# Four stages of a small transformer in one block, ordered by tiles of tokens

## Chip, cores and metric

One Trainium2 chip, all 8 NeuronCores. Each core runs the same program on its own sequence of 256 tokens. The time is the device time in microseconds (us) of the slowest core. Engines: PE is TensorE, DVE VectorE, ACT ScalarE, POOL GpSimd, SP the queue that issues the transfers.

## The reference, cut to what matters

```python
x = x + xattn(layernorm(x), ctx, ctx, L0 weights)        # 16 heads of 16, 256 context rows
x = x + stack(layernorm(x), ...)                         # 6 layers, below
x = x + xattn(layernorm(x), ctx, ctx, L1 weights)
x = x + ffn(layernorm(x), w_gate, w_up, w_down)          # 256 -> 768 -> 256, int32 / 127, silu
# one layer of the stack (16 heads of 64, windows of 64 with the window before):
#   x = x + Wo @ local_attention(rotary(l2norm(q)), rotary(l2norm(k)), v),  q, k, v = shift(x) @ Wqkv
#   x = x + W2 @ (a * gelu(gate)),  a, gate = layernorm(shift(x)) @ W1
# shift: the second half of the features comes from the token before
```

x and ctx are (8, 256, 256), one sequence for each core. A token in the cross attention needs all context rows but no other token of x. In the stack a tile of 128 tokens needs the last 64 keys and values and the last row of the tile before.

## The kernel before

The 256 tokens are two tiles of 128 rows (`TILES`). `transformer_kernel` (L1514) runs four blocks one after another, each with its own buffers and semaphores, closed by `nc.cleanup_on_exit()`: `attend_phase` (L864, first cross attention, names a_...), `stack_phase` (L98), `attend_phase` again (c_...), `ffn_phase` (L1375, f_...). All engines pass from one block to the next together.

Where accuracy asks for it a product in 32-bit floats is made of three fp32r products: each operand is split into a high part (`wh`, `xth`, made by a cast on ACT or POOL) and a low part (`wl`, `xtl`, a subtraction on DVE). That is so for the q, k, v projections of the stack (`project`, L253), for all products of the cross attentions but weighing the values, and for the FFN (`split3`, L1421). The rest is plain f32, of which a profile shows two entries a matmul.

`attend_phase` works on both tiles at once: turn context and rows (`ct`, `zt`), project k, q, v, turn the heads in pairs (`st`), then 8 groups of two heads. A group: scores of both tiles (PE L1024), maxima (DVE L1147), exponentials with their sum (ACT L1229), inverse of the sum (DVE L1152), normalising the probabilities (POOL L1296), turning them (PE L1035), copies out of PSUM (ACT L1237, DVE L1158), and every second group weighing the values (PE L1048). Then the output projection and one addition of both tiles (DVE L1167). In its free time POOL (`side.high`) and DVE (`side.low`) split weights that the next block needs: six units (1024 columns, 512 KB each) of layer 0 in the first attention, the FFN's in the second. The orders of all engines are written out by hand (`X_ORDERS`, L836).

`stack_phase` runs 6 layers times 2 tiles, 12 half-steps s (layer s // 2, tile s % 2). Each engine repeats one hand-written order (`PE_ORDER`, L60, and so on); an entry `what.idx.lag` means job idx of half-step n - lag in round n (`half_steps`, L85), so that up to three half-steps overlap. The chain of one: rows turned (`xt`, PE L338, its low part DVE L404), projections `qk` and `v` (PE L262 to L264), squares (ACT L596), rotary parts (DVE L417, L425) and their sum (POOL L704), inverse norms (POOL L709, L714), heads turned (`tr`), scores, masked maxima (DVE L457), exponentials (ACT L629), normalising (POOL L719), turning, weighing, output projection (`wo`, PE L326), addition (DVE L473), row shift by DMA, row statistics, inverse deviation (POOL), rows turned (`xnt`), hidden layer (PE L363), gelu (ACT), products (DVE), `w2` (PE L372), addition to y (DVE L537). The next layer's weight units pass through three slots of `raw`; ACT makes `wh` (L581) and DVE `wl` (L531).

`ffn_phase` takes both tiles at once, all matmuls 256 columns wide, and one store at the end (SP L1510).

## Time and profile before

| | us |
|---|---|
| median of 3 runs | 583.86 (582.75 to 597.16) |
| span of the profiled execution, slowest core | 566.0 (the 8 cores: 560.7 to 566.0) |
| busy in that span: PE, DVE, ACT, POOL | 475.6, 353.8, 366.6, 314.5 |
| mean granted TensorE clock of that core | 0.927 |
| first attention, stack, second attention, FFN (from the timeline) | 67.8, 417.8, 54.5, 25.9 |

The span is that of one execution, from the first to the last instruction of its slowest core; a run's time holds the launch as well. The total of the profiled execution by itself isn't given, so it is compared by its span. A matmul's duration is modelled and overlaps the next, so that the time from one start to the next is the better measure of its cost. The clock is given as a share of full speed, 1.0 being 2.4 GHz and 0.5 being 1.2 GHz.

### The profile page before, as it was taken

The numbers are of one execution on the slowest core, as the hardware profiler recorded it, in microseconds if no ns is written. First come the engines' busy times: TensorE is split into PE (matmuls) and PEld (weight loads), VectorE is DVE, ScalarE is ACT, GpSimd is POOL, SyncE is SP. The second block draws the span as 40 slices with busy tenths as digits, with TensorE's granted clock in tenths as the row PEclk, the third lists the DMA queues.
The fourth block names the chain that finished last, engine by engine and source line by source line (L and its number), as shares of the span: only waits on it lengthen the run. The fifth ranks groups of instructions, "written<-read, shape, count | busy, mean of one in ns | idle before, by whom it ended". The sixth has DMA issues, their size and how long they took to land. (4 is left out here: it accounts for less than half of the span.)

```text
span 566.0 us, 10741 instructions; the slowest of 8 cores (560.7 to 566.0 us)
## 1 busy us (share of the span) xinstructions
PE 475.6 (84%) x3512; PEld 375.0 (66%) x3512; DVE 353.8 (63%) x1123; ACT 366.6 (65%) x985; POOL 314.5 (56%) x353
## 2 busy tenths in 40 slices
PE   2887476989898998989899898989899885678757
PEld 2664355777776876777687677767677765566447
DVE  3586665668666686668756686667856622475623
ACT  3675038687785879678696878769696861267412
POOL 1286284786737686677747877474847521235500
PEclk9977877999899999999999999999999986867879
DMA  8600192004270142603352132703432000400000
GB/s 231 212 2 2 27 296 68 7 8 124 99 240 8 46 123 96 208 6 112 118 168 80 38 113 80 243 6 85 146 126 85 1 1 6 171 34 1 1 1 20
DMA packets 13759, 48.65 MB, mean 86 GB/s; under 512 B 1940, under 2 KB 5384, under 8 KB 12168
## 3 DMA queue, kind: packets, MB, share of 16 engines
q1 hardware_dynamic: 13704, 47.96, 26.6%
q8 instruction: 29, 0.48, 0.3%
q14 instruction: 26, 0.21, 0.1%
HBM read 46.91 MB, written 0.26 MB: 83 GB/s over the span
## 5 line engine op out<-in xcount | busy, mean ns | idle before, releaser
L629 ACT ACTIVATE probs<-probs,nbias,qsc 128x128 f32<-128x128 f32 x192 | 92.5, 485 | 19.5 <-DVE nbias L463 19.2
L719 POOL TENSOR_TENSOR probs<-probs,rinv 128x512 f32<-128x512 f32 x48 | 58.6, 1222 | 78.4 <-DVE rinv L469 78.4
L714 POOL TENSOR_TENSOR rn<-ssc,minus_half 128x8 f32<-128x8 f32 x48 | 79.6, 1658 | 4.0
L704 POOL TENSOR_TENSOR qk_tok<-qk_tok,rot_tmp 128x512 f32<-128x512 f32 x48 | 65.3, 1361 | 29.6 <-DVE rot_tmp L425 29.6
L262 PE MATMUL ps_mm<-wh,xth 128*128 128x512 f32 x144 | 64.7, 449 | 9.0 <-DVE wl L531 7.9
L363 PE MATMUL ps_mm<-xnT,w 128*128 128x128 f32 (+1 forms) x528 | 64.6, 284 | 3.9 <-DVE xnT L500 3.9
L363 PEld LDWEIGHTS ps_mm<-xnT,w 128*128 128x128 f32 (+1 forms) x528 | 62.7, 197 | 6.3 <-issue 6.3
L263 PE MATMUL ps_mm<-wl,xth 128*128 128x512 f32 x144 | 58.4, 406 | 0.0
L417 DVE TENSOR_TENSOR qk_tok<-ps_mm,rope 128x512 f32<-128x512 f32 x48 | 33.1, 690 | 40.0 <-issue 29.6
L264 PE MATMUL ps_mm<-wh,xtl 128*128 128x512 f32 x144 | 58.0, 403 | 0.0
L457 DVE CUSTOM_DVE_ANT_0 probs<-ps_sim,mask 128x128 f32<-128x128 f32 x192 | 44.3, 286 | 18.3 <-PE ps_sim L278 13.7
L326 PE MATMUL ps_wo<-wo,oT 128*128 128x256 f32 x192 | 49.5, 391 | 0.0
L596 ACT ACTIVATE squares<-ps_mm 128x512 f32<-128x512 f32 x48 | 28.7, 599 | 31.8 <-PE ps_mm L264 31.8
L531 DVE TENSOR_TENSOR wl<-raw,wh 128x1024 fp32r<-128x1024 f32 x33 | 44.9, 1359 | 0.0
L638 ACT COPY probsT<-ps_pt 128x512 f32<-128x512 f32 x48 | 27.7, 577 | 24.8 <-PE ps_pt L295 24.8
L262 PEld LDWEIGHTS ps_mm<-wh,xth 128*128 128x128 f32 x144 | 28.1, 195 | 16.4 <-ACT qT L618 9.0
L326 PEld LDWEIGHTS ps_wo<-wo,oT 128*128 128x128 f32 x192 | 34.9, 192 | 5.7 <-issue 1.0
L372 PE MATMUL ps_mm<-w,hid 128*128 128x256 f32 (+1 forms) x144 | 37.8, 396 | 0.2 <-DVE hid L509 0.2
L629 ACT ACTIVATION_READ_ACCUMULATOR probs<-probs,nbias,qsc 128x1 f32 x192 | 36.3, 189 | 0.0
L425 DVE TENSOR_TENSOR rot_tmp<-ps_mm,rope 128x256 f32<-128x256 f32 x96 | 35.8, 414 | 0.0
L581 ACT CAST wh<-raw 128x1024 fp32r<-128x1024 f32 x33 | 34.5, 1044 | 0.0
L350 PE MATMUL ps_mm<-ident,qk_tok 128*128 128x128 f32 x192 | 30.1, 280 | 5.2 <-DVE qk_tok L439 4.8
(230 smaller groups left out, 1115.5 us busy)
## 6 DMA issues: line engine op xcount, KB each, us to landing
raw<-in_stack_w SPq DMA_DIRECT2D x30, 512.0 KB, 4.3
...
```

Source lines behind the costliest of these rows:

```text
L262: pe.matmul(out[:], xth[:, k, tokens], wh[:, at, cols], start=k == 0, stop=False)
L263: pe.matmul(out[:], xth[:, k, tokens], wl[:, at, cols], start=False, stop=False)
L264: mm = pe.matmul(out[:], xtl[:, k, tokens], wh[:, at, cols], start=False, stop=k == KD - 1)
L326: mm = pe.matmul(ps_wo[:, 0:DIM], oT[:, s % 2, p, :], wo[:, p, :], start=p == 0, stop=p == PAIRS - 1)
L363: mm = pe.matmul(out[0:width, j * P:(j + 1) * P], w1[:, k, f, 0:width], xnT[:, k, :], start=k == 0, stop=k == KD - 1)
L372: mm = pe.matmul(out[:, 0:DIM], hid[0:rows, f, :], w2[0:rows, f, :], start=i == 0, stop=i == FT - 1)
L457: mm = ve.tensor_tensor_reduce(out=probs[:, qd, c, :], in0=ps_sim[h][:, j, :], in1=mask[:, tile(s), :], scale=1.0, scalar=-1.0e30, op0=ALU ...
L531: ve.tensor_tensor(wl[:, at, :], raw[:, n % RAW_SLOTS, :], wh[:, at, :].bitcast(F32), ALU.subtract).then_inc(w_ready, 1)
L629: mm = sc.activation(probs[:, qd, c, :], probs[:, qd, c, :], ACT.Exp, bias=nbias[:, qd, c:c + 1], scale=qsc[:, s % 2, 4 * qd + c:4 * qd + ...
L704: gp.tensor_tensor(qk_tok[:, idx, :], qk_tok[:, idx, :], rot_tmp[:, i % 2, :], ALU.add).then_inc(qk_rotated, 1)
L714: gp.tensor_tensor(rn[:, s % 2, which, heads], ssc[:, s % 2, which, heads], minus_half[:], ALU.pow).then_inc(rn_ready[which], 1)
L719: gp.tensor_tensor(probs[:, qd], probs[:, qd], rinv[:, qd, :].unsqueeze(2).broadcast_to([P, 4, P]), ALU.mult).then_inc(normed, 1)
```

## The change

All four stages become one block, `transformer_block`, with one set of buffers and semaphores and one written-out order for each engine from start to end. An entry is now `what.idx.s`, with s the half-step, the attention pass (0 to 3: tile 0 and 1 of the first, tile 0 and 1 of the second) or the tile. The beginning and end of TensorE's order, the beginning of POOL's and the whole of SP's, then the core of the code (helper functions and most buffers are left out):

```diff
+PE_ORDER = """
+    xzt.0.0 xct.0.0 xk.0.0 xq.0.0 xzt.0.1 xv.0.0 xstq.0.0 xstq.1.0 xstk.0.0 xstk.1.0 xstk.2.0 xs.0.0 xsm.2.0 xsm.3.0
+    xs.2.0 xq.0.1 xturn.0.0 xsm.6.0 xsm.7.0 xstk.3.0 xturn.1.0 xs.4.0 xsm.10.0 xweigh.0.0 xsm.11.0 xturn.2.0 xturn.3.0
+    xs.6.0 xweigh.1.0 xstq.0.1 xturn.4.0 xsm.14.0 xsm.15.0 xturn.5.0 xs.0.1 xstq.1.1 xturn.6.0 xweigh.2.0 xs.1.1
+    xturn.7.0 xweigh.3.0 xs.2.1 xturn.0.1 xwo.0.0 xs.3.1 xturn.1.1 xt.0.0 xs.4.1 xturn.2.1 xweigh.0.1 xs.5.1 xturn.3.1
+    qk.0.0 qk.1.0 qk.2.0 xs.6.1 xturn.4.1 xweigh.1.1 v.0.0 xs.7.1 xturn.5.1 tr.0.0 qk.3.0 xweigh.2.1 xturn.6.1 tr.1.0
+    tr.2.0 xturn.7.1 scores.0.0 xweigh.3.1 scores.1.0 xwo.0.1 v.1.0 tr.3.0 turn.0.0 scores.2.0 xt.0.1 weigh.0.0
+    scores.3.0 turn.1.0 qk.0.1 qk.1.1 qk.2.1 turn.2.0 weigh.1.0 qk.3.1 weigh.2.0 v.0.1 turn.3.0 wo.0.0 wo.1.0
+    weigh.3.0 tr.0.1 tr.1.1 wo.2.0 wo.3.0 scores.0.1 tr.2.1 tr.3.1 scores.1.1 scores.2.1 v.1.1 scores.3.1 xnt.0.0
...
+    wo.3.10 xstk.0.1 xstk.1.1 tr.0.11 tr.1.11 tr.2.11 tr.3.11 scores.0.11 xstk.2.1 xstk.3.1 scores.1.11 xnt.0.10
+    scores.2.11 hidden.0.10 turn.0.11 scores.3.11 hidden.1.10 hidden.2.10 turn.1.11 weigh.0.11 w2.0.10 turn.2.11
+    weigh.1.11 wo.0.11 wo.1.11 xzt.0.2 weigh.2.11 turn.3.11 xq.0.2 weigh.3.11 wo.2.11 wo.3.11 xstq.0.2 xs.0.2 xs.1.2
+    xstq.1.2 xnt.0.11 xs.2.2 xturn.0.2 hidden.0.11 hidden.1.11 xs.3.2 hidden.2.11 xturn.1.2 w2.0.11 xs.4.2 xweigh.0.2
+    xturn.2.2 xzt.0.3 xs.5.2 xturn.3.2 xq.0.3 xweigh.1.2 xs.6.2 xturn.4.2 xs.7.2 xturn.5.2 xstq.0.3 xstq.1.3 xturn.6.2
+    xweigh.2.2 xs.0.3 xsm.2.3 xsm.3.3 xturn.7.2 xs.2.3 xsm.6.3 xsm.7.3 xweigh.3.2 xturn.0.3 xturn.1.3 xwo.0.2 xs.4.3
+    xweigh.0.3 xturn.2.3 xsm.10.3 xsm.11.3 xturn.3.3 fzt.0.0 xs.6.3 xsm.14.3 xweigh.1.3 xsm.15.3 xturn.4.3 xturn.5.3
+    fgu.0.0 xweigh.2.3 xturn.6.3 fgu.1.0 xturn.7.3 fgu.2.0 xweigh.3.3 xwo.0.3 fdown.0.0 fzt.0.1 fgu.0.1 fgu.1.1
+    fgu.2.1 fdown.0.1
+"""
...
+POOL_ORDER = """
+    xdev.0.0 xzero.0.0 xdev.0.1 high.3.0 high.4.0 xnorm.0.0 xnorm.1.0 xnorm.2.0 xnorm.3.0 high.5.0 high.6.0 xnorm.4.0
+    xnorm.5.0 xnorm.6.0 xnorm.7.0 xnorm.0.1 xnorm.1.1 xdev.1.0 xnorm.2.1 high.7.0 xnorm.3.1 rope.0.0 xnorm.4.1
+    xnorm.5.1 high.8.0 rotate.0.0 rotate.1.0 normk.0.0 xnorm.6.1 rotate.2.0 xnorm.7.1 normq.0.0 rotate.3.0 normk.1.0
+    normalise.0.0 xdev.1.1 normq.1.0 normalise.1.0 normalise.2.0 normalise.3.0 rotate.0.1 rotate.1.1 normk.0.1
...
+SP_ORDER = """
+    x.0.0 x.0.1 ctx.0.0 ident.0.0 raw.0.0 raw.1.0 bias.0.0 raw.2.0 raw.3.0 raw.4.0 consts.0.0 raw.5.0 raw.6.0
+    load_w1.0.0 raw.7.0 raw.8.0 raw.9.0 raw.10.0 raw.11.0 load_wo.0.0 raw.12.0 raw.13.0 load_w2.0.0 bias.0.1 shift.0.0
+    raw.14.0 raw.15.0 raw.16.0 raw.17.0 raw.18.0 shift.0.1 raw.19.0 load_wo.1.0 load_w2.1.0 load_w1.1.0 shift.0.2
+    raw.20.0 raw.21.0 raw.22.0 shift.0.3 load_wo.2.0 load_w1.2.0 raw.23.0 raw.24.0 raw.25.0 load_w2.2.0 shift.0.4
+    raw.26.0 raw.27.0 raw.28.0 shift.0.5 load_wo.3.0 raw.29.0 raw.30.0 raw.31.0 load_w1.3.0 shift.0.6 load_w2.3.0
+    raw.32.0 raw.33.0 raw.34.0 shift.0.7 load_wo.4.0 raw.35.0 raw.36.0 raw.37.0 load_w1.4.0 load_w2.4.0 raw.38.0
+    raw.39.0 shift.0.8 raw.40.0 raw.41.0 shift.0.9 load_w1.5.0 load_wo.5.0 load_w2.5.0 shift.0.10 shift.0.11 ffn.0.0
+    ffn.1.0 ffn.2.0 store.0.0 store.0.1
+"""
...
+    def slot_free(n):
+        if n < UNIT_SLOTS:
+            return []
+        if n == UNIT_SLOTS:
+            return [(xk_done, 1), (xv_done, 1)]
+        if n < UNIT_SLOTS + X_UNITS:
+            return [(xwo_done, TILES)]
+        l, u = (n - UNIT_SLOTS - X_UNITS) // QKV_UNITS, (n - UNIT_SLOTS - X_UNITS) % QKV_UNITS
         s = TILES * l + 1
...
+        def project_context(p, which):
+            out = bank("xv" if which else "xk", 0, p)
+            pe.wait_ge(ctl_ready, p + 1)
+            pe.wait_ge(w_ready, X_FIRST[p] + 1)
+            for t in range(TILES):
+                tokens = slice(t * P, (t + 1) * P)
...
+        def x_score(i, g, h):
+            rows = slice(HALF * h, HALF * (h + 1))
+            p = i // 2
+            pe.wait_ge(stk_moved, XQ * p + g // 2 + 1)
+            pe.wait_ge(stq_moved, 2 * i + g // 4 + 1)
+            pe.matmul(x_score_bank(g, h, i)[:, 0:SEQ], qstack[p][rows, g, :], kstack[p][rows, g, :], start=True,
+                      stop=True).then_inc(xsim_done, 1)
...
+        def x_project_outputs(i):
+            out, p = bank("xwo", 0, i), i // 2
+            pe.wait_ge(otl_ready, XQ * (i + 1))
+            pe.wait_ge(w_ready, X_FIRST[p] + 3)
+            for q in range(XQ):
+                mm = split3(out[:, 0:DIM], oth[:, q, :], otl[:, q, :], *x_weights(p, *((1, 2 + q) if q < 2 else (2, q - 2))),
+                            q == 0, q == XQ - 1)
+            mm.then_inc(xwo_done, 1)
...
+        def f_gate_up(t, g):
+            out = bank("fgu", g, t)
+            pe.wait_ge(fzt_moved, t + 1)
+            pe.wait_ge(ffn_ready, 2 * FFN_PARTS // 3)
+            for which in range(2):
+                for j in range(2):
...
         def mask_and_max(s, qd):
             g = QUADS * s + qd
             dve.wait_ge(sim_done, sims(s, qd))
             if s:
                 dve.wait_ge(pt_done, QUADS * (s - 1) + qd + 1)
+            else:
+                dve.wait_ge(xk_done, 1)
+                dve.wait_ge(xv_done, 1)
             for j in range(2):
                 for h in range(2):
...
+        def ln_norm(k, t):
+            i = t if k < 2 else TILES + t
+            dve.wait_ge(ln_dev[k], t + 1)
+            if k in (0, 2):
+                if i:
+                    dve.wait_ge(xzt_done, i)
+                out = z[:]
+            elif k == 1:
+                out = y[:, cols_of(t)]
+            else:
+                if t:
+                    dve.wait_ge(fzt_done, t)
+                out = fz[:]
+            ve.tensor_scalar(out, (x_sum if k < 2 else y)[:, cols_of(t)], ln_mv[:, k, t, 0:1], ln_rstd[:, k, t:t + 1],
+                             ALU.subtract, ALU.mult).then_inc(ln_ready[k], 1)
```

```diff
...
+        def x_exponentials(i, g):
+            G = XGROUPS * i + g
+            if G >= 2:
+                act.wait_ge(xpt_done, G - 1)
+            for h in range(2):
+                act.wait_ge(max_ready, 2 * G + h + 1)
+                sc.activation(x_probs[:, G % 2, h, :], x_score_bank(g, h, i)[:, 0:SEQ], ACT.Exp,
+                              bias=nmax[:, G, h:h + 1], accum_out=xrsum[:, G, h:h + 1]).then_inc(xexp_done, 1)
+        def x_move_even(i, g):
...
+        def x_normalise(i, g):
+            G = XGROUPS * i + g
+            pool.wait_ge(xrinv_ready, G + 1)
+            part = x_probs[:, G % 2]
+            gp.tensor_tensor(part, part, xrinv[:, G, :].unsqueeze(2).broadcast_to([P, 2, SEQ]), ALU.mult).then_inc(xnormed, 1)
...
+        def ffn_part(u):
+            pool.wait_ge(ffn_in[u // 3], 16)
+            cols = slice(512 * u, 512 * (u + 1))
+            gp.tensor_scalar(ffn_w[:, cols], ffn_ints[:, cols], 1.0, 1.0 / 127.0, ALU.mult, ALU.mult).then_inc(ffn_ready, 1)
...
+        def load_ffn(j):
+            sp.wait_ge(qk_done, 4 * HALVES)
+            sp.wait_ge(v_done, 2 * HALVES)
+            cols = slice(j * FFN_COLS // 3, (j + 1) * FFN_COLS // 3)
+            sp.dma_start(ffn_ints[:, cols], d.ffn_w[:, cols]).then_inc(ffn_in[j], 16)
+        def store(t):
+            sp.wait_ge(out_ready, t + 1)
+            sp.dma_start(d.out[t * P:(t + 1) * P, :], out_tile[:, t, :]).then_inc(out_stored, 16)
```

What it comes to, part by part:

- The cross attentions go by tile. Context, keys and values are made once a pass (`xct`, `xk`, `xv`, `xstk`, and `xkl`, `xkh` on DVE and ACT), queries, scores, exponentials, normalising, turning, weighing and outputs once a tile, in groups of two heads of one tile. A group uses the two banks `ps_sim` (`xs`), or for single groups of the first and last pass two of the three general banks (`xsm`). The stack's `turn` and `weigh` share one bank each with the attentions'.
- Layer normalisations between the stages are made a tile at a time (`ln`, `xdev`, `norm`). Tile 0's first half-step of the stack (`xt.0.0`) stands in TensorE's order after three of tile 1's eight score groups. Context, keys and values of the second attention are projected in the stack's half-steps 8 to 10, and its tile 0 runs beside half-step 11.
- All weight units pass through the three `raw` slots: 3 of the first attention (n = 0 to 2), 36 of the stack, 3 of the second attention. `high` is on ACT, for n = 3 to 8 on POOL.
- The FFN goes by tile, in plain f32 with 128 and 256 columns: its int32 weights are scaled in place by POOL (`ffn`, 9 parts of 512 columns), with no low parts; loads start once all of the stack's projections are done. Each tile is stored by itself.
- In the stack: the factor 8 of the query's scale goes into the squares (scale 1/8 on ACT), so that `qsc` and its DVE operation fall away; keys and values lie in `kX`, `kY` and `vX`, `vY`, so that the copies on ACT are one for tile 0 and two for tile 1 each. x is added back on POOL in the last layer's `add_b2`. What each half-step computes on TensorE is the same. Its order now differs from half-step to half-step.
- Memory: keys, queries and values of the first attention lie in the later buffers of the stack (`w1`, `wo`, `w2`, `oT`), so SP's first loads of these wait for that attention to end; the FFN's weights lie in the unit slots.

## Rows read from the trace of the kernel before

**Rows 1.** Windows: length, busy (entries) of each engine, clock, DMA share, GB/s.
```profile
0.00:67.80 67.80, 41.92 (x260) 31.75 (x260) 39.75 (x71) 32.72 (x97) 27.61 (x32) 0.87 0.31 93
132.00:426.00 294.00, 274.83 (x2155) 217.31 (x2154) 207.07 (x730) 228.02 (x597) 195.11 (x202) 0.99 0.34 109
457.00:485.60 28.60, 20.14 (x130) 16.46 (x130) 5.82 (x23) 8.14 (x24) 3.55 (x5) 0.76 0.01 3
485.60:540.10 54.50, 40.88 (x260) 31.19 (x260) 33.02 (x64) 29.95 (x92) 24.18 (x29) 0.78 0.14 54
540.10:566.00 25.90, 16.29 (x112) 15.51 (x112) 7.08 (x14) 5.30 (x8) 1.00 (x3) 0.85 0.03 11
```

**Rows 2.** Waits of PE, 132 to 426: us in total, times, longest.
```profile
PE ps_mm L262 <- DVE wl L531: 7.9, 5, 1.6
```

**Rows 3.** Timeline of DVE in the stack: start, duration, operation.
```profile
69.09 0.49 DVE L404 TENSOR_TENSOR xtl<-ps_mm,xth 128x128 fp32r<-128x128 f32 x2 [1.10 <-ACT xth L588]
96.00 0.49 DVE L404 TENSOR_TENSOR xtl<-ps_mm,xth 128x128 fp32r<-128x128 f32 x2
...
128.95 0.48 DVE L404 TENSOR_TENSOR xtl<-ps_mm,xth 128x128 fp32r<-128x128 f32 x2
...
423.38 0.48 DVE L404 TENSOR_TENSOR xtl<-ps_mm,xth 128x128 fp32r<-128x128 f32 x2
...
485.08 0.43 DVE L537 TENSOR_TENSOR y<-ps_mm,y 128x256 f32<-128x256 f32 x1 [2.09 <-PE ps_mm L372]
```

**Rows 4.** Timeline of the two attentions, all engines.
```profile
22.83 0.51 PE L1024 MATMUL a_ps_sim<-a_stacked 64*128 64x256 f32 x4
...
486.62 0.69 DVE L1080 TENSOR_TENSOR y<-y,x_sum 128x512 f32<-128x512 f32 x1 [1.12 <-PEq L1540]
...
499.83 0.51 PE L1024 MATMUL c_ps_sim<-c_stacked 64*128 64x256 f32 x4
...
526.63 4.48 POOL L1296 TENSOR_TENSOR c_probs<-c_probs,c_rinv 128x512 f32<-128x512 f32 x4 [0.35 <-DVE c_rinv L1152]
...
539.38 0.69 DVE L1167 TENSOR_TENSOR y<-c_ps_mm,y 128x512 f32<-128x512 f32 x1 [1.47 <-PE c_ps_mm L961]
```

**Rows 5.** Groups by line, whole span: busy us, mean ns, idle before.
```profile
L714 POOL TENSOR_TENSOR rn<-ssc,minus_half 128x8 f32<-128x8 f32 x48 | 79.6, 1658 | 4.0
L704 POOL TENSOR_TENSOR qk_tok<-qk_tok,rot_tmp 128x512 f32<-128x512 f32 x48 | 65.3, 1361 | 29.6 <-DVE rot_tmp L425 29.6
L531 DVE TENSOR_TENSOR wl<-raw,wh 128x1024 fp32r<-128x1024 f32 x33 | 44.9, 1359 | 0.0
L1296 POOL TENSOR_TENSOR c_probs<-c_probs,c_rinv 128x512 f32<-128x512 f32 x16 | 17.0, 1083 | 17.2 <-DVE c_rinv L1152 17.2
L1229 ACT ACTIVATE c_probs<-c_ps_sim,c_nmax 128x256 f32<-128x256 f32 x32 | 14.9, 493 | 1.1 <-DVE c_nmax L1147 0.8 <-PE c_ps_pt L1035 0.3
L1147 DVE TENSOR_REDUCE c_nmax<-c_ps_sim 128x2 f32<-128x512 f32 x16 | 10.5, 685 | 4.7 <-PE c_ps_sim L1024 4.7
L1229 ACT ACTIVATION_READ_ACCUMULATOR c_probs<-c_ps_sim,c_nmax 128x1 f32 x32 | 7.2, 225 | 0.0
L1348 POOL TENSOR_SCALAR wh<-first_raw 128x1024 fp32r<-128x1024 f32 x6 | 6.2, 1043 | 9.2 <-DMA first_raw<-in_stack_w 9.2
```

**Rows 6.** Timeline of PE: a hidden layer in the middle and the last one.
```profile
314.31 5.14 PE L363 MATMUL ps_mm<-xnT,w 128*128 128x128 f32 x44 [0.32 <-DVE xnT L500]
...
473.77 8.00 PE L363 MATMUL ps_mm<-xnT,w 128*128 128x128 f32 x44 [0.91 <-DVE xnT L500]
```

**Rows 7.** Timeline of SP: the store of the output.
```profile
562.94 0.40 SPq L1510 DMA_DIRECT2D out_x<-f_out  x1
```

**Rows 8.** Timeline of POOL, 132 to 166: one operation at two lengths.
```profile
131.93 1.93 POOL L719 TENSOR_TENSOR probs<-probs,rinv 128x512 f32<-128x512 f32 x1 [3.41 <-DVE rinv L469]
...
160.60 1.04 POOL L719 TENSOR_TENSOR probs<-probs,rinv 128x512 f32<-128x512 f32 x1 [3.41 <-DVE rinv L469]
```

More of the change, by code:

```diff
@@ L69 @@
-POOL_ORDER = chain("""rope.0.-1 normalise.1.2 normalise.2.2 rotate.0.1 normalise.3.2 rotate.1.1 normk.0.1 normq.0.1 rotate.2.1
-    rotate.3.1 deviation.0.2 add_b2.0.2 normk.1.1 normq.1.1 normalise.0.1""")
-SP_ORDER = chain("""raw.0.-2 load_w1.0.1 raw.1.-2 load_w2.0.1 raw.2.-1 raw.3.-1 shift.0.1 load_wo.0.0 raw.4.-1 raw.5.-1""")
-BANK_USES = ("xt", "qk", "v", "tr", "xnt", "hidden", "w2")
-MM_BANKS = 3
+XHEADS = 16
+XDH = DIM // XHEADS
+XGROUPS = XHEADS // 2
+XQ = XHEADS // 4
+XROWS = P // 4
+X_UNITS = 3
@@ L76 @@
+X_COLS = (UNIT, UNIT, UNIT // 2)
+HID = 768
+HT = HID // P
+FFN_COLS = 3 * KD * HID
+FFN_PARTS = FFN_COLS // 512
 UNIT_SLOTS = 9
 RAW_SLOTS = 3
[L81 to L95 removed]
@@ new lines, in mm_bank_read @@
+        if use == "xstk":
+            return stk_moved, XQ * s + idx + 1
+        if use == "xzt":
+            return ztl_ready, s + 1
+        if use == "xq":
+            return q_biased, s + 1
+        if use == "xstq":
+            return stq_moved, 2 * s + idx + 1
+        if use == "xsm":
+            return xexp_done, 2 * XGROUPS * s + idx + 1
+        if use == "xwo":
+            return x_summed, s + 1
+        if use == "fzt":
+            return fzt_moved, s + 1
+        if use == "fgu":
+            return fprod_ready, 3 * s + idx + 1
@@ L375, in _, with rows_turned @@
-        for what, idx, s in half_steps(PE_ORDER):
+        def rows_turned(s):
+            out, t = bank("xt", 0, s), tile(s)
+            if s == 0:
+                pe.wait_ge(ident_in, 16)
+            if s >= TILES:
+                pe.wait_ge(y_ready, s - TILES + 1)
+            else:
+                pe.wait_ge(ln_ready[1], s + 1)
+            for k in range(KD):
+                mm = pe.transpose(out[:, k * P:(k + 1) * P], y[:, t * DIM + k * P:t * DIM + (k + 1) * P], ident[:])
+            mm.then_inc(xt_done, 1)
@@ new lines, in hidden @@
+        def hidden(s, idx):
+            out = bank("hidden", idx, s)
+            pe.wait_ge(w1_in, 16 * (layer(s) + 1))
+            pe.wait_ge(xnf_ready, s + 1)
+            for j, f in enumerate(HIDDEN_BANKS[idx]):
+                width = MIXED if f == FT - 1 else P
+                for k in range(KD):
+                    mm = pe.matmul(out[0:width, j * P:(j + 1) * P], w1[:, k, f, 0:width], xnT[:, k, :],
+                                   start=k == 0, stop=k == KD - 1)
+            mm.then_inc(hidden_done, 1)
@@ new lines, in f_down @@
+        def f_down(t):
+            out = bank("fdown", 0, t)
+            pe.wait_ge(ffn_ready, FFN_PARTS)
+            for f in range(HT):
+                if f % 2 == 0:
+                    pe.wait_ge(fprod_ready, 3 * t + f // 2 + 1)
+                at = 2 * KD * HID + f * DIM
+                mm = pe.matmul(out[:, 0:DIM], fhid[:, f, :], ffn_w[:, at:at + DIM], start=f == 0, stop=f == HT - 1)
+            mm.then_inc(fdown_done, 1)
+        for what, idx, s in jobs(PE_ORDER):
+            if what in MM_BANK_USES:
+                wait_mm_bank(what, idx, s)
@@ L661, in _ @@
+        sc.activation(warm[:], minus_half[:, 0:1], ACT.Exp)
+        for what, idx, s in jobs(ACT_ORDER):
             if what == "xt":
```

1651 lines of the change are left out of this document (810 added, 841 removed).

## The prediction

> **What bounds the kernel now.** Read first the busy time by stretches [rows 1]. The reader is to see five stages that don't overlap, with very different density. In the middle of the stack (132 to 426 us) TensorE is busy 274.8 of 294 us at a granted clock of 0.99, while DVE, ACT and POOL are busy 207, 228 and 195: there TensorE is the bound. In the first attention, the thin end of the stack, the second attention and the FFN no engine is busy more than 75%, and the clock is down to 0.74 to 0.87: those stages are chains of short operations, each waiting for the one before. Next the waits of TensorE in the middle [rows 2]: of its 19 us of idle time (294.0 - 274.8) 7.9 are five waits for the low part of a weight unit. Then the marks of the chain on DVE [rows 3]: the turned rows of half-step 0 are ready at 69.1, of half-step 1 at 96.0, of 2 at 128.95 and of 11 at 423.4, so a half-step takes (423.38 - 128.95) / 9 = 32.7 us; the rows leave the stack at 485.1. The profiled execution has a span of 566.0 us; the median of the runs shown is 583.86, so 17.9 us lie around the span, and I leave them as they are.
>
> So the 566 us are 69.1 to the stack's first projection, 354.3 from there to half-step 11, and 142.6 for the rest. I cost the three apart.
>
> **Head, 69.1 us before.** Three things change: only tile 0's attention has to be done before `xt.0`; the end of the first block, 1 us or so, is gone; the normalisation is per tile. The weights that the first scores need are now units of 512 KB, so I move those scores from 22.8 [rows 4] to 20.5. Then 8 groups of one tile. In the second attention both tiles' 8 groups run from 499.83 to the last POOL normalisation at 526.63 + 4.48 = 531.1 [rows 4], 3.9 us a group. One tile a group has half the work, so it costs at least 1.96, and if it were all latency it would still be 3.9. The loop through one pair of score banks: scores and signals 0.6, a maximum 0.4 (half of the 0.69 of 512 columns), two exponentials, the second ending 2 x 0.49 us later [rows 5], and the read-out of its sum, some 2.1 in all. I take 2.1, since it is a sum of rows and near the half; odd groups of this tile even have a bank of their own (`xsm`). 8 x 2.1 = 16.8. Behind the last group: from 531.1 to the added rows at 540.1 the old kernel takes 9.0 for two tiles [rows 4]; one tile has half of the transposes and projections, I take 6.8. Normalising one tile's rows 2.4, turning them 1.5, and 2.0 for the weight halves that POOL and DVE now do between the groups. 20.5 + 16.8 + 6.8 + 2.4 + 1.5 + 2.0 = 50. Gain 19.1; bounds: with 1.96 a group and nothing added 24, with 3.9 a group 5.
>
> **From half-step 0 to 11, 354.3 us before.** From `xt.0` to `xt.1` the old kernel takes 26.9, with TensorE thinly used. Now tile 1's attention is in this gap. POOL's order between the two deviations `xdev.1.0` and `xdev.1.1` is: 6 probability normalisations at 1.08, 4 rotations at 1.36, 3 inverse norms at 1.66, with their clamp about 2.0, 2 weight halves at 1.04 [rows 5], one stack normalisation, the rope tables (some 3 us) and the deviation itself: 6.5 + 5.4 + 6.0 + 2.1 + 1.1 + 3 + 1.2 = 25.3. TensorE's share of it I take as less: a whole half-step is 30.5 (below), of which hidden layer and outputs aren't in the gap, while some 10 of tile 1's attention are. So the gap is POOL's, 28 with a few waits: 1.1 dearer. From `xt.1` on a half-step is TensorE's. Its floor is 274.83 / 9 = 30.5, its ceiling what it is, 32.7. In the new order `low` of a unit stands a full unit earlier before the `qk` that needs it; if only those waits go, it is 32.7 - 7.9 / 9 = 31.9. I take that; the other edits of the stack (no `qsc` on DVE, one value copy less in tile 0 on ACT) are on engines with 8 to 10 us of spare time a half-step [rows 1] and cost nothing on the path, as long as that spare time is there. Projecting the context for the second attention moves in here (`xct`, `xk`, `xv`): 24 matmuls of 256 columns and 4 transposes. The 260 entries of the first stage took 41.92 us at a clock of 0.87 [rows 1], which is 0.14 each at full clock, so 28 x 0.14 = 3.9 us on TensorE, on the path. Sum 28 + 10 x 31.9 + 3.9 = 350.9. Gain 3.4; bounds: 30.5 a half-step gives 18, 32.7 gives a loss of 4.
>
> **Tail, 142.6 us before.** From `xt.11` to the rows leaving the stack it was 485.08 - 423.38 = 61.7. The second half of it is thin (20.1 busy of 28.6 at a clock of 0.76 [rows 1]); tile 0's rows are out one half-step earlier, near 453, so its second attention can start there. What it puts into TensorE's queue between the pieces of half-step 11 (`xstk`, `xstq`, `xq`, scores) I cost at 4; against it the hidden layer, 8.00 us here, is 5.14 at full clock [rows 6]. 62.5. Behind it stands tile 1 alone. Before its first scores: the old stage has 499.83 - 486.62 = 13.2 for both tiles with the context; without the context and for one tile 9.4, during which tile 0's groups 4 to 7 end. Groups 8 x 2.1 = 16.8, the end of the attention 6.4, its add and normalisation 2.9. FFN in plain f32: `fgu` has 24 matmuls, 48 entries of the kind of which 44 take 5.14 to 8.00 [rows 6], I take 7; turning before it 1.1; `fdown` mostly behind the last product 3.2; the last add 0.4; from the store's issue to the end 3.1 as before [rows 7]. 9.4 + 16.8 + 6.4 + 2.9 + 1.1 + 7 + 3.2 + 0.4 + 3.1 = 50.3, and 2.7 because tile 0's FFN (`fgu` is 16 entries in a row, some 2 us) is pushed between tile 1's transposes. 53. The FFN's weights, nine POOL operations, and their loads are hidden: they wait for the last `v` projection, some 60 us before use. Sum 62.5 + 53 = 115.5. Gain 27.1; bounds: no added cost and full clock 33, groups at 3.9 12.
>
> **Sum.** 50 + 350.9 + 115.5 = 516.4 of span, against 566.0; with 17.9 around it 534.3. I say 534.
>
> **A rule against the change.** DVE and POOL now work at the same time in the stretch in which they set the pace. Like operations of POOL take 1.04 and 1.93 us [rows 8], so something holds POOL up at times; the mean of 1.08 to 1.36 that I use holds the average of it. The Trainium skill, "SBUF — State Buffer", section "SBUF: two separate sides", says that the two engines share a port pair that is locked for a whole instruction, also by a DVE operation with two SBUF inputs against a POOL operation that reads SBUF. By that rule the trace's 1.93 agrees, and with each split holding a POOL operation the sum would be the 545 of rival (a) in place of 534.
>
> **Rivals.**
> (a) The port. Each weight split on DVE (1.36 [rows 5], two SBUF inputs) holds the POOL operation beside it for its length. In the head five splits and two key parts (half the size) stand between the groups, in the gap to `xt.1` two more splits: 8 x 1.36 = 11 us, if each hits. For it: POOL paces both stretches. Against: the splits can fall into POOL's waits, as the means show. 534 + 11 = 545.
> (b) Latency. A one-tile group takes 3.0, not 2.1, since each signal is paid per tile now: 8 x 0.9 at both ends, and the overlapped gap to `xt.1` 5 longer: 534 + 19 = 553. For it: no engine is full in these stages. Against: odd groups have their own bank.
> (c) The order removes nearly all of TensorE's waits: 30.5 to 31 a half-step and full clock at the ends, 534 - 10 - 8 = 516.
> (d) Not faster: the hand-fixed queues couple the tiles so that each half-step gets longer. Place: POOL's queue, where a rotation or an inverse norm stands behind a normalisation whose probabilities come late, so the `tr` transposes of TensorE wait. It decides when it costs more than the ends bring: 19.1 + 27.1 - 3.9 - 1.1 = 41.2 over 11 half-steps, 3.7 us each, a half-step of 36.4. Against: POOL has 195 busy of 294 [rows 1]. 584.
> (e) The change doesn't overlap what it says: the first units of the stack are now loaded through three raw slots rather than six, and `qk.0` of the first half-step waits for them; the tile's attention ends early for nothing. Price: the head's gain falls to about 9, 544. Against: SP has nothing else to wait for there.
>
> **Chances.** Forecast (range 520 to 545) 0.50, (a) 0.08, (b) 0.14, (c) 0.12, (d) 0.10, (e) 0.06. The range from 514 to 558 holds all but (d) and the far ends of (b) and (c). Faster by over 2% (below 572, about what a measurement of this kernel can tell from no change) is everything but (d): 0.90; (d) is split, within 2% 0.06, slower 0.04.
>
> **What would show it.** Right: the first `xtl` near 50 us and the second near 78; spacing of `xtl` 31.9 in the middle, with no wait for `wl`; the last stack `y` near 463 (50 + 350.9 + 62.5), the end near 516. Wrong: a spacing of the first exponentials' groups near 3 (b); POOL means well above 1.1 and 1.4 in the first 80 us (a); TensorE waiting for `qk_tok` or `probs` in the middle (d); TensorE waiting for `wl` before 80 us (e). The prediction fails as a whole if TensorE's busy share in the middle falls below 0.85.

## The result, and the profile after

| | before | after | ratio |
|---|---|---|---|
| first measurement, median (5 and 5 runs) | 582.97 us | 547.18 us | 0.9377 [0.9338, 0.9416] |
| second measurement, later (19 and 4 runs) | 569.5 us | 546.54 us | 0.959 [0.9566, 0.9615] |

The changed kernel is faster by 6.2% in the first measurement and by 4.1% in the second. It takes the same in both; it is the kernel before that differs. The later timed runs come with the spans of their cores, and these settle what the 17.9 us "around the span" were: in all 125 timed runs that list their cores the time is 1.7 to 1.9 us over the slowest span. Where the kernel before takes 569, its slowest core has a span of about 567 and a granted clock of 0.93; where it takes 583, that core has 581 to 582 and 0.87 (581.8 for 583.58). The three runs shown before (median 583.86) list no cores, but by this a profile with a span of 566.0 is of an execution of some 568 us, not of one of 583.86, and the change is to be read against that: 568 to 546. That is a gain of 21.6 us in span, where 49.6 were forecast. The runs were taken in five series; the kernel before took about 570 in two of them and 583 in three. Chip number 4 stands beside a 569.5 and, later, beside a 583, so it isn't shown what in the chip or the time makes the difference.

The changed kernel in the second measurement, cores and then stretches of the slowest (columns as in [rows 1]):

```profile
core 4: 544.4 us, clock 0.947
core 6: 532.0 us, clock 0.965
```

```profile
0.00:58.72 58.72, 38.05 (x241) 28.96 (x241) 35.41 (x85) 28.39 (x83) 23.33 (x29) 0.80 0.51 141
122.70:426.70 304.00, 279.29 (x2184) 225.69 (x2181) 209.19 (x717) 223.61 (x577) 195.87 (x212) 0.99 0.28 95
457.00:490.60 33.60, 29.93 (x228) 25.09 (x227) 16.18 (x53) 19.95 (x52) 9.77 (x14) 0.90 0.20 73
490.60:544.40 53.80, 43.01 (x373) 34.55 (x372) 25.87 (x76) 23.42 (x76) 19.21 (x25) 0.90 0.02 6
```

The ends are denser than in [rows 1], the middle is not: TensorE is busy 0.92 of it against 0.935. VectorE's marks, which answer [rows 3]:

```profile
58.72 0.47 DVE L845 TENSOR_TENSOR xtl<-ps_mm,xth 128x128 fp32r<-128x128 f32 x2
...
86.89 0.48 DVE L845 TENSOR_TENSOR xtl<-ps_mm,xth 128x128 fp32r<-128x128 f32 x2
...
122.65 0.49 DVE L845 TENSOR_TENSOR xtl<-ps_mm,xth 128x128 fp32r<-128x128 f32 x2
...
426.73 0.48 DVE L845 TENSOR_TENSOR xtl<-ps_mm,xth 128x128 fp32r<-128x128 f32 x2
...
490.69 0.43 DVE L977 TENSOR_TENSOR y<-ps_mm,y 128x256 f32<-128x256 f32 x1 [1.43 <-PE ps_mm L631]
```

and TensorE's waits from 122.7 to 426.7, which answer [rows 2]:

```profile
PE ps_mm L611 <- DVE xn L927: 9.6, 9, 2.7
PE ps_sim L542 <- DVE mx L894: 4.1, 6, 1.2
PE ps_mm L604 <- DVE qk_tok L880: 3.1, 6, 1.0
PE ps_sim L537 <- DVE mx L894: 2.8, 5, 1.2
```

| stretch, us | before | predicted | after (core 4) |
|---|---|---|---|
| to xtl of half-step 0 | 69.1 | 50 | 58.7 |
| from there to half-step 11 | 354.3 | 350.9 | 368.0 |
| to the last stack y | 61.7 | 62.5 | 64.0 |
| to the end | 80.9 | 53 | 53.7 |
| span | 566.0 | 516.4 | 544.4 |
| around it | 17.9 (assumed) | 17.9 | 1.8 |

The last stack y was forecast "near 463" and comes at 490.7. The waits for `wl` are gone from the middle, as forecast, and the middle is no shorter. The spacings of xtl on this core are 28.2, 35.8 and 37.9 (34.3 on core 0), then 196.9 for six together (195.3 before), 37.3 and 31.9.

### The profile page after: what moved, and what is told of

The parts are those of the page before. It is cut to its first block, busy times and chain, and to the rows that moved or that the text cites. A ratio compares the mean times of both kernels' runs of the same rounds, so it can differ in the third digit from the quotient of the medians.

```text
span 555.6 us, 11117 instructions; the slowest of 8 cores (535.3 to 555.6 us)
## 1 busy us (share of the span) xinstructions
PE 491.8 (89%) x3652; PEld 395.3 (71%) x3652; DVE 355.6 (64%) x1151; ACT 364.6 (66%) x981; POOL 313.0 (56%) x360
## 4 chain that ended last, share of the span: by engine, by line
PE 63%; POOL 14%; DVE 9%; issue 6%; DMA 4%; ACT 2%; SPq 1%; POOLq 0%; DVEq 0%; ACTq 0%
PE ps_mm L621 13%; POOL rn L1429 6%; PE ps_mm L511 6%; PE ps_mm L631 6%; PE ps_mm L513 5%; PE ps_mm L512 5%; PE ps_wo L581 5%; POOL qk_tok L1416 3%; PE ps_pt L715 3%; PE ps_pt L551 3%; DMA shifted<-y 3%; PE ps_mm L757 2%; PE ps_o L726 2%; PE ps_sim L537 2%; PE ps_o L568 1%
## 5 line engine op out<-in xcount | busy, mean ns | idle before, releaser
L1434 POOL TENSOR_TENSOR probs<-probs,rinv 128x512 f32<-128x512 f32 x48 | 51.3, 1081 | 97.7 <-DVE rinv L906 97.7
L1241 ACT ACTIVATE probs<-probs,nbias,rn 128x128 f32<-128x128 f32 x192 | 92.7, 489 | 7.8 <-DVE nbias L900 7.7
L1429 POOL TENSOR_TENSOR rn<-ssc,minus_half 128x8 f32<-128x8 f32 x48 | 85.6, 1784 | 4.0
L621 PE MATMUL ps_mm<-xnT,w 128*128 128x128 f32 (+1 forms) x528 | 73.4, 307 | 2.5 <-DVE xnT L937 2.3
L621 PEld LDWEIGHTS ps_mm<-xnT,w 128*128 128x128 f32 (+1 forms) x528 | 71.0, 219 | 5.1 <-issue 4.8
L971 DVE TENSOR_TENSOR wl<-raw,wh 128x1024 fp32r<-128x1024 f32 (+1 forms) x42 | 56.2, 1363 | 4.0 <-ACT wh L1188 4.0
L1471 POOL TENSOR_TENSOR x_probs<-x_probs,xrinv 128x512 f32<-128x512 f32 x32 | 35.4, 1112 | 35.5 <-DVE xrinv L1076 35.4
L858 DVE TENSOR_TENSOR qk_tok<-ps_mm,rope 128x512 f32<-128x512 f32 x48 | 32.9, 684 | 12.0 <-issue 6.6
L1241 ACT ACTIVATION_READ_ACCUMULATOR probs<-probs,nbias,rn 128x1 f32 x192 | 37.3, 194 | 0.0
L1188 ACT CAST wh<-raw 128x1024 fp32r<-128x1024 f32 (+1 forms) x36 | 36.2, 1029 | 1.1 <-DMA raw<-in_a_w 1.1
L631 PE MATMUL ps_mm<-w,hid 128*128 128x256 f32 x144 | 36.2, 400 | 0.1
L866 DVE TENSOR_TENSOR rot_tmp<-ps_mm,rope 128x256 f32<-128x256 f32 x96 | 35.8, 415 | 0.3 <-POOL qk_tok L1416 0.3
```

Of the source, the lines that this page charges most:

```text
L621: mm = pe.matmul(out[0:width, j * P:(j + 1) * P], w1[:, k, f, 0:width], xnT[:, k, :], start=k == 0, stop=k == KD - 1)
L631: mm = pe.matmul(out[:, 0:DIM], hid[:, f, :], w2[:, f, :], start=i == 0, stop=i == FT - 1)
L971: ve.tensor_tensor(wl[:, slot(n), 0:width], raw[:, n % RAW_SLOTS, 0:width], wh[:, slot(n), 0:width].bitcast(F32), ALU.subtract).then_inc(w ...
L1241: mm = sc.activation(probs[:, qd, c, :], probs[:, qd, c, :], ACT.Exp, bias=nbias[:, qd, c:c + 1], scale=rn[:, s % 2, 0, 4 * qd + c:4 * qd ...
L1429: gp.tensor_tensor(rn[:, s % 2, which, heads], ssc[:, s % 2, which, heads], minus_half[:], ALU.pow).then_inc(rn_ready[which], 1)
L1434: gp.tensor_tensor(probs[:, qd], probs[:, qd], rinv[:, qd, :].unsqueeze(2).broadcast_to([P, 4, P]), ALU.mult).then_inc(normed, 1)
```

## The experiments

In the expectations, "theory A" and "theory B" are two accounts of the same thing, each with the time that it would give.

**The 16 us outside the span.** The changed kernel was run again (`a1_same`), and the two differences in the program's frame were tried: the cleanup behind a block, and the memory reserved for DMA descriptors.

```diff
+    with nc.cleanup_on_exit(), ExitStack() as ctx:                  # a2: the changed kernel
+    nc = bacc.Bacc(..., dynamic_dma_scratch_size=1024)              # a3: the kernel before
-        with nc.cleanup_on_exit(), ExitStack() as ctx:              # a4: the last block of the kernel before
+        with ExitStack() as ctx:
```

> The changed kernel as it is, for a profile beside which the others of this call can be laid. In its five timed runs the time stood 1.8 us over the span of the slowest core (547.18 against 545.4), where the prediction had kept 17.9 us. Expected: 545 to 548 us, a slowest core at 543 to 546, and 1.5 to 2 us between them; spacing of the stack's half-steps 33 to 35 us on a core with a clock of 0.94 as in the first profile, not 31.9.

> The changed kernel with its one block put inside the same cleanup (clear every semaphore on GpSimd, then a barrier) as each of the four blocks of the kernel before. Theory A: the time outside the span is that cleanup; then 547 + 16 = 563 us, with the span as it was, or a span that is longer by what the clears take. Theory B: the time outside comes from the memory that the kernel before leaves reserved for DMA descriptors: then no change, 547.

> The kernel before with the smaller reserve for DMA descriptors (1024 bytes a partition) that the changed kernel asks for, and nothing else changed. Theory B (the reserve costs the time outside the span): 583 - 16 = 567 us with the span at 566. Theory A (the cleanup): 583, no change.

> The kernel before without the cleanup behind its last block (the other three stay). Theory A with the last cleanup alone as its seat: 583 - 16 = 567 us. If each of the four cleanups costs the same: 583 - 4 = 579. Theory B: 583.

Measured: `a1_same` 546.54 us; `a2_cleanup` 547.41; `a3_before_scratch` 569.75, ratio to the kernel before 1.0001 [0.9985, 1.0017]; `a4_before_last` 569.38, ratio 0.9996 [0.9972, 1.002]. Neither the cleanup nor the reserve costs anything that can be measured. Both theories explained a number that wasn't there: the kernel before itself took 569.5 in this series.

**Each overlap taken back.** In `b1_head_undone` the jobs of tile 1's first attention (15 on TensorE, among them `xs.4.1` to `xwo.0.1`) stand ahead of `xt.0.0`. In `b2_tail_undone` the first ten of tile 0's second attention stand behind `w2.0.11`.

```diff
-    ... xwo.0.0 xs.3.1 xturn.1.1 xt.0.0 xs.4.1 xturn.2.1 xweigh.0.1 xs.5.1 xturn.3.1 qk.0.0 ...
+    ... xwo.0.0 xs.3.1 xturn.1.1 xs.4.1 xturn.2.1 xweigh.0.1 ... xwo.0.1 xt.0.0 qk.0.0 ...
-    ... wo.1.11 xzt.0.2 weigh.2.11 turn.3.11 xq.0.2 ... xs.0.2 xs.1.2 xstq.1.2 xnt.0.11 xs.2.2 ... w2.0.11
+    ... wo.1.11 weigh.2.11 turn.3.11 ... xnt.0.11 ... w2.0.11 xzt.0.2 xq.0.2 xstq.0.2 xs.0.2 xs.1.2 ...
```

> The changed kernel with the head's overlap taken back: on each engine's list all of tile 1's first attention stands ahead of the stack's first job, as in the kernel before; all else as changed. xtl of half-step 0 then comes at 67 to 70 us (58 with the overlap on a core whose clock fell, 69.1 in the kernel before). Theory 'carried': what the head gains is kept to the end, so the total grows by 11, to 557 to 558 us. Theory 'given back in the fill': the stack's first half-steps lose tile 1's attention and its weight splits as company and fall from 27.7 + 35.7 to about the 26.9 + 32.9 of the kernel before, so the total grows by only 7 to 8, to 554.

> The changed kernel with the tail's overlap taken back: what stood of tile 0's second attention beside the last half-step (its norm, turn, queries and three score groups: ten jobs on TensorE, fourteen on VectorE) now stands behind that half-step's last job; tile 0's FFN stays beside tile 1's attention. Theory A, the end hangs on tile 1's own chain from its last stack y (53 us): tile 0 finds room in tile 1's waits, and the total grows by 2 to 4, to 549. Theory B, the prediction's, that the overlap is what shortened the tail: the moved part of some 12 us comes on top, less the 3 us by which the last half-step gets shorter, so 555.

Head: 562.91 us, 16 more than the changed kernel. xtl of half-step 0 comes at 73.4 to 80.3, later than in the kernel before: TensorE is now alone with the waits of one tile, and its clock is half (0.50 from 60 to 80 us on core 4). Of these 15 to 22 us the fill, the first half-step of the stack, gives back 4.5 to 5: the first spacing is 22.6 to 23.7, while the second stays at 35.3 to 35.7. Both theories had the size too small; "given back" is right in kind. Tail: 566.52 us, 20 more. On the slowest core the last stack y stands at 491.87 of 565.2, so 73.3 follow it instead of 53.7, and the last half-step (from xtl of 11 to y: 64.2) got no shorter. Theory A (549) falls; theory B (555) is right in its cause and 11 us too small. So both overlaps shorten the kernel, by 16 and 20 us together with what the clock does: behind the last stack y it is 0.81 here on the slowest core and 0.72 on core 0, against 0.90 in the changed kernel, and no run holds the clock while it takes an overlap back. The changed kernel was not timed in this series, in which the kernel before took 583.58; it is compared by its two other measurements, which agree.

**The clock in the head.** The changed kernel itself, `a1_same`, shows a difference without an edit: core 6 ran the same list as core 4 at the full clock. From 20 to 40 us (length, TensorE's busy time, clock, DMA share, GB/s), core 4:

```profile
20.00:30.00 10.00, 7.37 (x43) 0.78 0.44 137
30.00:40.00 10.00, 8.41 (x56) 0.54 0.76 200
```

and core 6:

```profile
20.00:30.00 10.00, 7.00 (x56) 1.00 0.64 213
30.00:40.00 10.00, 7.02 (x68) 1.00 0.39 145
```

The same four transposes, first on core 4, then on core 6:

```profile
32.57 1.11 PE L715 MATMUL ps_pt<-ident,x_probs 128*128 128x128 f32 x4
```

```profile
32.55 0.66 PE L715 MATMUL ps_pt<-ident,x_probs 128*128 128x128 f32 x4
```

The first is at 1.2 GHz, the second at 2.4. Core 4 had xtl at 58.7, core 6 at 51.3. The DMA rates differ as well. So idle matmuls were put into the waits, 39 in the head and 28 in the tail (the first two places are shown):

```diff
+        def fill(count, added):
+            if added:
+                pe.wait_ge(y_added, added)
+            for _ in range(count):
+                pe.matmul(ps_wo[:, 384:512], ident[:], ident[:], start=True, stop=True)
-    xs.2.0 xq.0.1 xturn.0.0 ...
+    fill.8.0 xs.2.0 xq.0.1 fill.4.0 xturn.0.0 ...
```

> The changed kernel with idle matmuls (identity by identity, 128 columns, into 128 unused columns of the bank of wo) put where TensorE waited in the head and in the tail, as many as fit the wait: 39 in the head, 28 in the tail. On the core whose head ran at the full clock (core 6 of the first run, xtl at 51.3, span 532.0) TensorE did the same list as on the others (xtl at 58, matmul pairs at half speed from 26 to 39 us, spans 537 to 544). Theory 'clock': the fillers keep the clock up on every core, xtl of half-step 0 at 51 to 52, the tail 2 to 3 us shorter, total 537 to 539. Theory 'latency': the chain through ScalarE, GpSimd and VectorE sets the head, the clock follows from nothing TensorE is given, total 546 to 548.

538.58 us, ratio to the kernel before 0.9219 [0.9169, 0.9269]. The head's clock is 1.00 on core 0,

```profile
20.00:30.00 10.00, 9.79 (x84) 1.00 0.47 138
30.00:40.00 10.00, 9.03 (x85) 1.00 0.61 185
```

and xtl of half-step 0 stands at 50.5 to 52.7 on all eight cores, near the prediction's 50. It does so at the DMA rates that core 4 had, 138 and 185 GB/s against its 137 and 200, so the clock is what core 6 had ahead of core 4. Spacings are unchanged. The cores end at 526.1 to 537.8, and what parts them is the tail. From 480 to 520 us, core 1 (span 537.8), then core 3 (526.8):

```profile
480.00:520.00 40.00, 34.91 (x295) 0.76 0.01 2
```

```profile
480.00:520.00 40.00, 34.09 (x322) 0.96 0.01 5
```

From xtl of 11 to the end it is 120.0 on the first and 112.2 on the second; in the changed kernel it was 116.0 to 118.6. So the fillers shortened the tail on four cores (to 110.7 to 112.2) and not on the four with the lower clock (119.0 to 120.0), and what the slowest core gained, it gained in the head.

**What spaces the half-steps.** Two edits on GpSimd's list. `b4` starts from the changed kernel and moves work; `c1` starts from the kernel with fillers and takes work away, so that its norms are no longer those of the reference:

```diff
-    ... normk.1.6 normq.0.6 normq.1.6 deviation.0.5 add_b2.0.5 ...          # b4
+    ... normk.1.6 normq.0.6 deviation.0.5 normq.1.6 add_b2.0.5 ...
             gp.tensor_tensor(rn[...], ssc[...], minus_half[:],
-                             ALU.pow).then_inc(rn_ready[which], 1)           # c1
+                             ALU.subtract).then_inc(rn_ready[which], 1)
```

> The changed kernel with GpSimd's two small operations for the FFN's norm put one norm job earlier (ahead of the 1.66 us power that held them) in half-steps 2 to 8 and 10. TensorE waited 5.1 us in 7 half-steps for the xn that hangs on them. Theory 'on the path': the spacing of the stack's half-steps falls by that wait, 0.6 us each, total 541 to 543. Theory 'the wait moves' (as the removed wait for weights did, which the prediction took off the spacing): TensorE's next waits, for the masked scores' maxima and the normalised keys, grow by the same, total 545 to 547.

> The kernel with fillers (538.6 us) with GpSimd's power of minus one half for the inverse norms (four of 1.66 us in each half-step) replaced by a subtraction on the same operands, some 0.25 us, so the norms and all that follows from them are not the reference's. Theory 'the chain through GpSimd spaces the stack': spacing of the half-steps falls from 32.7 to near TensorE's busy time, 30.4 to 31, total 538.6 - 11 x 1.7 = 520. Theory 'the fixed order of the lists and TensorE's own work space it': the waits for xn and keys vanish but the spacing stays over 32, total 533 or more.

`b4_pool_deviation`: 566.64 us, 20 more than the changed kernel in its two measurements. Part of that is clock: on core 2 (span 566.2) the clock was 0.81 from 260 to 295. On core 0 (span 551.6, clock 1.00 there) the stretch from xtl of 0 to xtl of 11 is 375.7, where core 0 of the changed kernel had 363.1, so the order itself costs 12.6. The two small operations now stand in GpSimd's queue before VectorE has their input, and hold the norm job behind them. GpSimd's waits from 188 to 360, core 0, and TensorE's from 153.6 to 358.9:

```profile
POOL vareps L1442 <- DVE mv L920: 6.5, 5, 1.5
```

```profile
PE ps_mm L612 <- DVE xn L928: 6.0, 4, 2.4
```

On the changed kernel's core 0 GpSimd had no such wait for `mv`, and the longest wait for xn in these half-steps was 1.0. Both theories fall: an earlier place in an ordered queue was a later one in effect.

`c1_no_power`: 521.38 us. GpSimd's operation, first in the kernel with fillers, then without the power:

```profile
L1440 POOL TENSOR_TENSOR rn<-ssc,minus_half 128x8 f32<-128x8 f32 x48 | 85.6, 1784 | 4.0
```

```profile
L1440 POOL TENSOR_TENSOR rn<-ssc,minus_half 128x8 f32<-128x8 f32 x48 | 14.0, 291 | 4.0
```

From xtl of 4 to 9, core 0 of each (columns as in [rows 1]): with fillers, then without the power.

```profile
184.80:347.80 163.00, 152.08 (x1180) 122.65 (x1180) 114.58 (x396) 121.72 (x313) 106.53 (x115) 0.99 0.36 115
```

```profile
177.90:335.20 157.30, 150.21 (x1180) 121.31 (x1180) 115.75 (x396) 121.41 (x313) 75.98 (x115) 1.00 0.37 116
```

The same 1180 matmuls take 32.6 and 31.5 us a half-step, and TensorE's idle time falls from 10.9 to 7.1; the waits for xn go from 3.9 to 1.5 and those for the keys from 1.7 to 0.4. The two kernels ran in different series, but `c2_rope_early` below, which keeps the power and ran beside `c1`, shows the same half-steps at the spacing of the fillers:

```profile
182.30:345.10 162.80, 152.10 (x1180) 122.70 (x1180) 114.48 (x396) 121.58 (x313) 106.40 (x115) 0.99 0.36 112
```

Over the whole stack, from xtl of 0 to 11, it is 365.3 with fillers, 364.1 in `c2` and 351.3 without the power. So the chain through GpSimd sets a part of the spacing, about 1.1 us of a half-step and 13 to 14 over the stack. The first theory expected 1.7 a half-step, 18.7 in all, and a spacing of 30.4 to 31; some waits stay. That its total (520) came out is luck: 7.4 us of the difference on core 0 are the tail, which ran at the full clock here and not with the fillers alone (112.3 against 119.7 from xtl of 11), and against `c2` of the same series the total is 8.5 us shorter.

**The kernel before once more, and a better order in the head.**

```diff
-    ... xnorm.3.1 rope.0.0 xnorm.4.1 ...                          # POOL
+    ... xnorm.0.1 rope.0.0 xnorm.1.1 ...
-    ... xmove.1.1 xmax.4.1 xbias.0.1 xinv.3.1 xinv.4.1 xt.0.0 ...  # DVE
+    ... xmove.1.1 xt.0.0 xmax.4.1 xbias.0.1 xinv.3.1 xinv.4.1 ...
-    ... xturn.4.2 xs.7.2 ... xweigh.3.3 xwo.0.3 ...               # PE
+    ... xturn.4.2 fill.5.12 xs.7.2 ... xweigh.3.3 fill.4.12 xwo.0.3 ...
```

The lines of PE stand for five places in the tail, with 19 more idle matmuls in all.

> The kernel before, unchanged, for a second profile. In nineteen timed runs on one chip its time was 569.5 us (slowest core 567 to 568, granted clock 0.93), in six on another 583.4 us (slowest core 581.5, clock 0.87 to 0.89 on that core), while the changed kernel took 546.5 to 547.2 us on two. The kernel before's granted clock row shows 0.81 nowhere in the first profile. Theory 'chip': where this profile has a core near 581 us, its clock row stands at 0.81 through stretches of the stack, and the half-steps there take 38 instead of 32 to 33 us; nothing lies around the span but 2 us. Theory 'around the span' (the prediction's 17.9): the cores stand at 566 with a time of 583.

> The kernel with fillers, with three changes of order: GpSimd's tables for the rotation (52.2 to 56.1 us, after which VectorE's first qk waited 1.3 us) are built ahead of tile 1's second normalisation, in a 2.6 us gap of GpSimd; VectorE's xtl of half-step 0 stands three jobs earlier; 19 more idle matmuls in waits of the tail. Theory 'GpSimd's list sets the fill' (it was busy 25.9 of the 27.7 us of half-step 0): the first spacing falls from 28.1 to 25 us and xtl of half-step 0 from 51.7 to 50.5, so 538.6 - 4 = 534 to 535 us. Theory 'given back at once': half-step 1, where TensorE waits for maxima and keys, grows by what half-step 0 loses, total 537 to 539.

`c0_before_again`: 569.06 us, slowest cores at 567 to 571; in this series the kernel before takes 571, so the trace of a run of 583 is still missing, and where in it the clock is low was not seen. The other theory, time "around the span", is ruled out by the timed runs of 583 in the result.

`c2_rope_early`: 529.88 us, ratio to the kernel before 0.9282 [0.925, 0.9314], the fastest version that computes what the reference does. VectorE's xtl comes at 50.2 on core 0, with the first spacing at 28.6: the second xtl gains 1.0 us in all. Stretch from the first xtl to the second, core 0: with fillers, then this one, then `c1`:

```profile
51.70:79.80 28.10, 22.39 (x184) 16.70 (x184) 23.48 (x72) 17.49 (x50) 26.28 (x32) 1.00 0.26 76
```

```profile
50.20:78.80 28.60, 23.35 (x204) 17.24 (x201) 24.61 (x77) 18.62 (x54) 22.15 (x22) 1.00 0.23 75
```

```profile
51.90:77.10 25.20, 21.39 (x176) 16.14 (x176) 21.74 (x72) 16.96 (x50) 19.51 (x32) 1.00 0.33 85
```

GpSimd lost 4.1 us of work in it and the stretch got no shorter, so "GpSimd's list sets the fill" falls as a sum over the list. But `c1`, where only the power in the chain is shorter, has the stretch at 25.2, 2.9 less: this suggests that what counts is which GpSimd operations stand in the chain, and not how much work GpSimd has. VectorE is busy 24.6 of the 28.6; no run tells what it adds. The 8.7 us between the totals of the two kernels are mostly not the edit's. Among cores of a clock of 0.98 or more the spans are 526.1 to 530.2 with fillers and 524.3 to 527.7 here. From xtl of 11 to the end all cores take 110.7 to 111.9 here, and `c1`, in the same series with only the first 28 fillers of the tail, 110.8 to 113.4; so the 19 more are worth some 1 us, and the tails of 119 to 120 belong to the other series.

**The long half-step.**

```diff
-    ... hidden.2.8 xct.0.1 weigh.0.9 w2.0.8 xk.0.1 xt.0.10 xv.0.1 ...
+    ... v.1.11 xct.0.1 ... scores.0.11 xk.0.1 xv.0.1 scores.1.11 ... w2.0.10 xstk.0.1 xstk.1.1 ...
```

> The kernel of the last run (529.9 us, xtl of half-step 9 to 10 spaced 37.3 us, 10 to 11 31.9, and 110.7 from there to the end on a core at the full clock) with the second context's projection taken out of half-step 9 and its stacking out of half-step 10, both put beside half-step 11, where TensorE waited 2.7 + 0.7 us for maxima and 0.8 + 1.5 + 1.1 for the second attention's first scores. Theory 'place': the 5.4 us by which that half-step is longer (3.1 of TensorE's work, the rest waits for VectorE, busy 29.8 of 37.3, and ScalarE, 30.2) come down to the part of TensorE's work that finds no wait: spacing 32.5 and 31, the tail longer by 2 to 4, total 526 to 528. Theory 'price': the projection costs its 5.4 us wherever it stands: spacing 32.5 and 31, the tail longer by 6 or more, total 530 or above.

550.38 us, in a series where the kernel before took 582.99. The clock of its cores ran from 0.92 to 1.00, so no ratio is given. At equal clocks (0.99 on core 0) its span is 530.4 against 525.0 for the last kernel, so it is slower. The spacing from xtl of 9 to 10 is 36.2 us still, against 37.3, with the projection gone from there; from xtl of 11 to the end it is 117.1 to 117.2 on the six cores at a clock of 0.98 or more, against 110.7 to 111.9. So the projection costs 1.1 us in the stack and 5 to 6 in the tail. Theory "price" has the tail and the total (530), theory "place" neither, and both had the spacing wrong (32.5). The profile shows what the half-step holds instead. VectorE, core 0, from 343.6 to 379.8:

```profile
350.29 2.35 DVE L985 TENSOR_TENSOR wl<-raw,wh 128x1024 fp32r<-128x1024 f32 x2
...
358.33 2.36 DVE L985 TENSOR_TENSOR wl<-raw,wh 128x1024 fp32r<-128x1024 f32 x2
...
369.52 3.78 DVE L985 TENSOR_TENSOR wl<-raw,wh 128x1024 fp32r<-128x1024 f32 x3
```

Seven weight splits, 8.5 us, where the half-steps before have two to four; they stand before the third `qk`, before the keys' norm and before the FFN's product. I take them for the cause, but no run moved them. In the kernel before, half-steps with five splits took 33.5 and those with one 31.6, which suggests that seven splits alone don't make 36.2.

## Why the prediction held in the sum and missed in its steps

The time was inside the wide range (514 to 558), 13 us above the number and 2 above the upper end of the forecast's own range (520 to 545). That it is so near is luck, by two errors of opposite sign: the span was forecast 28 us too short, and 16 us were added that don't exist. The gain in span was forecast at 49.6 us (19.1 head, 3.4 middle, 27.1 tail) and is 21.6 (10.4, a loss of 13.7, and 24.9).

- **"17.9 us lie around the span, and I leave them as they are": wrong.** It is 1.8 us. The median of three timed runs and a profile of a fourth execution were subtracted as if they were one. A gap of 3% between a span and a median should have been a question: which clock did the timed runs have?
- **Head, 50: right in its mechanism, 8.7 low on the slowest core.** At the full clock, first scores and groups came as costed: on core 6 the first scores stand at 20.3 (20.5 forecast, though no row gave that number) and the groups follow every 2.0 us. The fillers give 50.5 to 52.7 for xtl, and core 6 had 51.3 without them. The missing term is the clock. The durations were taken from rows at mixed clocks, and [rows 1] showed 0.87 in the old head; on core 4 the clock fell to 0.54 in 30 to 40 us and the groups came every 2.6. With the fillers xtl comes 4.5 to 7.6 us earlier on the seven cores whose clock had fallen. The Trainium skill, "TensorE: Matmul & The Clock Gate", section "What's actually happening", says that the slow state is the default and that activity releases it. The fillers' clock of 1.00 in the head agrees.
- **The gap to xtl of 1, 28: the number is right (28.2), the reason is not.** I summed GpSimd's list. With 4.1 us of it gone the gap stayed (`c2`); with the power short it fell to 25.2 (`c1`).
- **Spacing 31.9, "if only those waits go": the step that failed.** The five waits for `wl` went and the spacing stayed, at 32.8 over six half-steps (32.6 before). Instead TensorE waits for xn, maxima and keys, 19.6 us on core 4 in the four rows shown; in the kernel before the largest of the others was xn, with 4.3. My reading is that a half-step is bound by a chain that runs partly through TensorE and partly through VectorE and GpSimd, so that taking a wait out of TensorE's queue only lets it arrive earlier at the next. `c1` shows that chain in part: 31.5 once GpSimd's power is cheap. No run put the old places of the splits back, so it is not shown that these waits moved for this reason. The step cost 196.9 - 6 x 31.9 = 5.5 us.
- **Not foreseen: the second and third spacing.** 35.8 and 37.9 where 31.9 each was forecast, 10 us, the largest miss of the middle. It isn't tile 1's attention: without it (`b1`) the first spacing drops by 4.5 to 5, and the second and third stay at 35.3 and more and at 34.3 and more. Five weight splits stand between the second and the third xtl. The cause stays open; the kernel before had 32.9 and 34.3 there.
- **Context projection 3.9: its half-step was 5.4 longer (37.3 against 31.9), but mostly not through it.** `d1` takes it out and 1.1 goes away.
- **Tail, 62.5 and 53: right.** 64.0 and 53.7. `b2` shows the overlap as the cause, with the clock's share not parted from it.
- **Slips in the working.** The lowest clock in [rows 1] is 0.76, not 0.74; the terms of a group add up to 2.2, not 2.1; the bounds of the middle are a gain of 17.4 and a loss of 4.6, not 18 and 4. None of them moves the sum by more than 1 us.
- **Rivals.** (a), the port: GpSimd's normalisations in the attentions average 1.11 us against the 1.08 used, and in the first 90 us 1.18 as in the kernel before, so no. Single operations do take longer at times, as [rows 8] showed: a pair of the rope operations took 1.67 us with fillers and 0.60 in `c2`, where it stands 10 us earlier. (b), groups at 3.0: no, 2.0 at the full clock and 2.6 on core 4. (c), the waits vanish: no, the idle time of the middle rose from 19.2 to 24.7. (d) came nearest in the middle: the spacing grew, but by 1.2 a half-step (368.0 against 354.3), where 3.7 were needed. (e), its sign is there and its cause is not: TensorE waits once for `wl` before 80 us,

```profile
PE ps_mm L511 <- DVE wl L971: 4.8, 1, 4.8
```

but at 12.5 us and for the first attention's own weights, where the kernel before waited 4.3. `qk.0` of the first half-step doesn't wait for `wl`.
